# The causal mask of the first head of each pair: from TensorE matmuls to VectorE adds

**Trace summary.** How to read it: one execution, slowest core, us unless ns; L and a number is a source line. 1 busy time by engine, 2 the same in 40 slices (tenths; PEclk the granted TensorE clock), 3 DMA queues, 4 the chain that set the end, 5 groups by cost and what they waited for, 6 DMA issues and landing times. The chain is left out here.

```text
span 2222.1 us, 27736 instructions
## 1 busy us (share of the span) xinstructions
PE 2042.5 (92%) x10012; PEld 1695.6 (76%) x10016; DVE 1188.0 (53%) x2459; ACT 709.7 (32%) x1579; POOL 369.5 (17%) x472
## 2 busy tenths in 40 slices
PE   7699999999999999653559999999999999999997
PEld 6578888888888888542437888888888888888886
DVE  5577777777777777788874222222222222222254
ACT  4344444444444444332542121212212121221211
POOL 1212211112211112012221030301203030020300
PEclk9899999999999999865779999999999999999999
DMA  5100000000000000210001010100101010010011
GB/s 175 51 13 14 13 13 12 13 12 25 0 25 13 12 0 1 90 62 19 0 1 57 1 57 0 57 0 0 57 0 57 0 51 5 0 57 0 0 38 38
DMA packets 37929, 57.62 MB, mean 26 GB/s; under 512 B 2432, under 2 KB 14592, under 8 KB 37888
## 3 DMA queue, kind: packets, MB, share of 16 engines
q1 hardware_dynamic: 37888, 57.11, 7.5%
HBM read 52.91 MB, written 4.19 MB: 26 GB/s over the span
## 5 line engine op out<-in xcount | busy, mean ns | idle before, releaser
L1509 DVE TENSOR_TENSOR h<-up_bank,silu 128x512 f32<-128x512 f32 x128 | 88.5, 691 | 447.3 <-ACT silu L1408 447.1
L1408 ACT ACTIVATE silu<-gate_bank 128x512 f32<-128x512 f32 x128 | 76.6, 598 | 655.0 <-PE up_bank L89 655.0
L87 PE MATMUL gate_bank<-xt_hi,hi_gate 128*128 128x512 f32 x512 | 200.1, 391 | 3.2 <-DVE h L1509 3.2
L88 PE MATMUL gate_bank<-xt_lo,hi_gate 128*128 128x512 f32 x512 | 199.9, 390 | 0.0
L89 PE MATMUL gate_bank<-xt_hi,lo_gate 128*128 128x512 f32 x512 | 199.8, 390 | 0.0
L89 PE MATMUL up_bank<-xt_hi,lo_up 128*128 128x512 f32 x512 | 199.3, 389 | 0.0
L88 PE MATMUL up_bank<-xt_lo,hi_up 128*128 128x512 f32 x512 | 199.2, 389 | 0.0
L89 PE MATMUL down_bank<-hi_down,h_lo 128*128 128x512 f32 x512 | 199.2, 389 | 0.0
L88 PE MATMUL down_bank<-lo_down,h_hi 128*128 128x512 f32 x512 | 199.2, 389 | 0.0
L87 PE MATMUL down_bank<-hi_down,h_hi 128*128 128x512 f32 x512 | 199.2, 389 | 0.0
L87 PE MATMUL up_bank<-xt_hi,hi_up 128*128 128x512 f32 x512 | 199.2, 389 | 0.0
(11 more groups left out here) (284 smaller groups left out, 4726.5 us busy)
## 6 DMA issues: line engine op xcount, KB each, us to landing
raw_gate<-in_w_g SPq DMA_DIRECT2D x8, 1024.0 KB, 5.2
raw_up<-in_w_u SPq DMA_DIRECT2D x8, 1024.0 KB, 7.3
raw_down<-in_w_d SPq DMA_DIRECT2D x8, 1024.0 KB, 6.9
res<-in_x SPq DMA_DIRECT2D x4, 1024.0 KB, 7.8
raw_o<-in_w_o_t SPq DMA_DIRECT2D x8, 512.0 KB, 4.0
w_rows<-in_w_gate_up SPq DMA_DIRECT2D x4, 1024.0 KB, 6.1
out_y<-res SPq DMA_DIRECT2D x8, 512.0 KB, 3.2
x_t<-in_x_t SPq DMA_DIRECT2D x3, 1024.0 KB, 5.6
```

The source lines that it names most:

```text
L87: nc.tensor.matmul(out, w_hi, x_hi, start=start, stop=False)
L88: nc.tensor.matmul(out, w_hi, x_lo, start=False, stop=False)
L1408: nc.scalar.activation(silu[:], gate[f % 2][:], ACT.Silu).then_inc(silu_ready, 1)
L1509: nc.vector.tensor_tensor(h[:], up[f % 2][:], silu[:], ALU.mult).then_inc(h_ready, 1)
```

**Old kernel.**

- time, median of 3 runs (lowest to highest): 2225.43 us (2220.57 to 2226.38)
- span of the profiled execution: 2222.1 us
- busy over the span: TensorE matmul, VectorE, ScalarE: 2042.5 us (92%), 1188.0 us (53%), 709.7 us (32%)
- busy from 500 to 700 us (attention): TensorE, VectorE: 199.71 us, 149.25 us
- mask matmul, line 569: 128 times, mean 230 ns
- from the first score matmul to the first other matmul, even step 4 (562.08 to 565.66): 3.58 us
- the same, odd step 1 (519.77 to 522.98): 3.21 us
- even step 0 (scores from 511.00): maxima, pt_lo and mix start: 513.53, 516.93, 517.76 us

**Reference program.**

```python
scores = jnp.einsum('bhqd,bhkd->bhqk', query, key_s) * SCALE
causal = jnp.tril(jnp.ones((S, S), bool))
scores = jnp.where(causal[None, None], scores, -jnp.inf)
probs = jax.nn.softmax(scores.astype(jnp.float32), axis=-1)
attn = jnp.einsum('bhqk,bhkd->bhqd', probs, v)
```

**Patch.** VectorE adds the mask to the diagonal blocks of every group in both heads, ahead of the maxima. The mask matmuls of the first head go, and with them the bf16 copy of the identity. The count of the semaphore `masked` follows the step instead of the batch.

```diff
-            nc.vector.tensor_copy(g.ident_b[:], g.ident[:])
...
-                    last = nc.tensor.matmul(out, qr[:, h, tile], g.kr_lo[:, keys], start=False, stop=h == 1)
-                    if h == 0:
-                        last = nc.tensor.matmul(out[:, q * P:n], g.ident_b[:], g.mask[:], start=False, stop=True)
+                    last = nc.tensor.matmul(out, qr[:, h, tile], g.kr_lo[:, keys], start=False, stop=True)
                     if q != 2:
                         last.then_inc(score_mm, 1)
...
-            def maxima(j, h, pairs_before):
+            def maxima(j, h):
 
                 for i, group in enumerate(GROUPS):
                     dve.wait_ge(score_mm, NG * j + i + 1)
-                    if h:
-                        diagonal = score[i][:, DIAGONALS[i]].rearrange("p (q k) -> p q k", k=P)
-                        nc.vector.tensor_tensor(diagonal, diagonal,
-                                                g.mask[:].unsqueeze(1).to_broadcast([P, len(group), P]),
-                                                ALU.add).then_inc(masked, 1)
-                        dve.wait_ge(masked, NG * pairs_before + i + 1)
+                    diagonal = score[i][:, DIAGONALS[i]].rearrange("p (q k) -> p q k", k=P)
+                    nc.vector.tensor_tensor(diagonal, diagonal,
+                                            g.mask[:].unsqueeze(1).to_broadcast([P, len(group), P]),
+                                            ALU.add).then_inc(masked, 1)
+                    dve.wait_ge(masked, NG * j + i + 1)
                     for q in group:
                         last = nc.vector.tensor_reduce(neg_max[:, h, q:q + 1], score_at(q), AX_X, ALU.max, negate=True)
                     last.then_inc(max_ready, 1)
```

More of the change, by code:

```diff
@@ L821, in use @@
                                     front_one(kind, p, a, index + i)
-                    maxima(j, s % 2, B * p + s // 2)
+                    maxima(j, s % 2)
                     if s % 2 == 0:
@@ L1560, in build @@
             ident = m.sb("ident", [P, P])
-            ident_b = m.sb("ident_b", [P, P], BF16)
             mask = m.sb("mask", [P, P], BF16)
```

**Predicted.** TensorE sets attention's pace, but a chain over VectorE and ScalarE back to its mix was taken to hold it up. Punctual steps 1, steps 6 6 and steps 0 5 us sum to 12 us slower: 2238 us, likely 2221 to 2248.

**After the run.** Change in run time: +0.42%.

The changed kernel takes 2232.82 us, median of 5 runs (2232.24 to 2235.28), against 2225.43 us before. The ratio is 1.0042, 95% interval 1.0029 to 1.0055: slower, by 6.5 to 12.2 us (the ratio itself stands for 9.3 us). The profiled execution has a span of 2230.9 us, 8.8 above that of before.

A forecast was written before the change was run, and what follows sets the result against it.

The forecast's parts named there:

- Late steps: Steps 6 and 0, VectorE late from weight splits: mix 0.87 and 0.76 us later, 7 times each: 6 and 5 us.
- Punctual steps: About 17 attention steps like step 4: freed 0.4 us becomes a wait, mix some 0.05 us later, 1 us in all.
- Odd steps: Odd attention steps, with projections between: claimed to lose nothing.
- The other side: VectorE reaches scores earlier, slack suffices, 13 us of matmuls saved whole: 2212 us; faster by over 0.3% had chance 0.15.

**Why the prediction of 2238 us, 12 us slower, held.**

- **The cause.** Attention became 11.5 us longer since the chain from the scores over VectorE and ScalarE back to TensorE's mix ends the even steps once the adds stand on it. Before, TensorE waited for it only in steps 6, for 0.40 us; now it waits about 1.07 us in steps 0, 0.5 in steps 2 and 4, and 1.08 in steps 6. With the adds put on top of the mask matmuls, attention took 17.6 us more; with the mask of the first heads left out entirely it took 7.4 us less; the change has both and took 11.5 us more. Of the 12 us that 32 steps of 0.37 us seem to offer, 4.6 were never to be had, because TensorE would only have waited longer in steps 0 and 6.
- **Late steps, the step that carried the sum.** The forecast was 0.87 us for each step 6 and 0.76 us for each step 0, in which VectorE comes to the scores late from splitting weights. They measured 0.79 and 0.70 us: the forecast was a tenth too much. The two adds ahead of the second group's maxima were put at 0.32 and 0.46 us, which is already 0.78; the rest, for an overlap of the reduces that would be lost, did not show. With the weight split moved into a gap of VectorE ahead of step 6, and the adds where they were, the step fell from 10.47 to 9.36 us, below the 9.68 us of the kernel before, and attention by 7.65 us. So the price there is the lateness, not VectorE's load; about 2.8 of the 7.65 us are the wait that these steps had before the change, by estimate.
- **Punctual steps.** It was said that in steps 2 and 4 the freed 0.4 us turns into a wait and the mix starts 0.05 us later. Steps 2 lost 0.04 and steps 4 lost 0.10 us, and TensorE's wait ahead of the mix went from nothing to 0.48 and 0.46 us. The mechanism is as forecast: in a step 4 the second group's maxima came 0.16 us later into the step (0.15 was said), pt_lo 0.16, and the mix 0.08. The matmuls do free 0.37 to 0.42 us there when no add follows, and the adds alone lengthen the step by 0.38 to 0.40 us: nearly even.
- **Odd steps.** Said to lose nothing; they changed by -0.3 us in all.
- **The other side.** The sentence that gave 2212 us took the whole 13 us of matmuls as gain if VectorE came in time. No such case was there: even the kernel with no mask at all in the first heads gained only 5.6 us (2216.01 against 2221.62 on one chip). That TensorE was busy 199.71 of 200 us did not mean that it alone set the pace: the records show 0.15 of the 0.40 us that it waited in a step 6, and a chain with 0.1 us of slack bounds a step almost as much as a busy engine.
- **The total.** The medians differ by 7.4 us, with an interval from 6.5 to 12.2, and the forecast of 12 lies at its upper end, while the steps in the profile say 11.5. The sum was made of steps of attention, and that is where it held; against the medians it is too large by 4.6 us. In the profiled execution, 8.8 us longer, the difference to 11.5 is the start of the launch, where the first scores came 1.8 us earlier (that moved by 2.3 us among three kernels with the same code up to there), and 0.9 us behind attention.

**What to carry to other kernels.**

When work goes from a busy engine to one with idle time, look for the place where the idle engine's result comes back, and measure the slack there step by step: here 0.1 us decided over 0.4 us of freed matmuls. If the receiving engine arrives late, first move what makes it late into a gap where it waits anyway: this alone gave back 7.65 us, without taking away any work. An engine that is 99.9% busy in the records can still be held by a chain: compare the starts of neighbouring instructions between steps that wait and steps that don't. Leaving the work out entirely tells what it was really worth.

**What the runs showed of the hardware.**

Two kernels that mask the first heads twice, by matmuls and by adds, and differ in one 128x128 copy ahead of VectorE's loop, on VectorE or on GpSimd, took 2267.41 and 2237.42 us (medians against 2221.62 and 2223.5 of the kernel before). In the slower one VectorE had five issue gaps of 3.6 us at most, one at the start of each pass behind a jump back of the loop, and one instruction queue moved 29 packets from 200 to 900 us instead of 6, 3 of them in the 10 us around each gap. The Trainium skill, in "Runtime: NRT & Kernel Launch", section on instruction fetch mechanics, says that a taken branch whose target isn't in the engine's small window of code makes it fetch that code by DMA before it goes on. The trace agrees in the gaps, their place behind the jump and the packets; whose code the packets carry it does not show. That one instruction ahead of the loop can decide it is what these two runs show; moving the same copy did not help the kernel that masks in steps 2 and 4, and why is open. The changed kernel itself, with 6 packets, has none of this.
